# Local attention in a float32 transformer: one group of sums over the values, transposes of q and k ahead of the product with wo, low parts of q and k ahead of the residual

**Profiler page.** How to read it: one execution, slowest core, us unless ns; L and a number is a source line. 1 busy time by engine, 2 the same in 40 slices (tenths; PEclk the granted TensorE clock), 3 DMA queues, 4 the chain that set the end, 5 groups by cost and what they waited for, 6 DMA issues and landing times. The chain is left out here.

```text
span 1814.5 us, 34723 instructions; the slowest of 8 cores (1803.3 to 1814.5 us)
## 1 busy us (share of the span) xinstructions
PE 1494.2 (82%) x12526; PEld 1115.8 (61%) x12526; DVE 1269.1 (70%) x3191; ACT 1003.7 (55%) x2447; POOL 479.1 (26%) x649
## 2 busy tenths in 40 slices
PE   4698885769999799699997986799999966876767
PEld 2366774347787699577876885444444434765657
DVE  3774997569998565599885665388888815853854
ACT  3312430658878554488885442247777743852663
POOL 1262852054453000454540002100000014402310
PEclk9798896889999899899998997869999987988898
DMA  4000100021000100210001002412222102011000
GB/s 106 24 24 18 33 5 1 1 61 35 21 13 6 34 19 1 61 30 25 13 6 29 25 24 82 149 49 72 61 62 71 40 1 82 4 52 61 20 8 15
DMA packets 42858, 65.38 MB, mean 36 GB/s; under 512 B 8426, under 2 KB 26496, under 8 KB 41024
## 3 DMA queue, kind: packets, MB, share of 16 engines
q1 hardware_dynamic: 41472, 62.04, 11.8%
q0 software_dynamic: 288, 0.79, 0.2%
q10 hardware_dynamic: 928, 0.34, 0.1%
HBM read 51.78 MB, written 8.52 MB: 33 GB/s over the span
## 5 line engine op out<-in xcount | busy, mean ns | idle before, releaser
L2243 DVE TENSOR_REDUCE ah_mpart<-ah_ps_m 128x1 f32<-128x1024 f32 x192 | 228.2, 1217 | 54.0 <-PE ah_ps_m L2283 53.9
L2204 ACT ACTIVATE ah_pm<-ah_ps_s 128x512 f32<-128x512 f32 x384 | 204.6, 597 | 60.4 <-PE ah_ps_s L2301 56.0
L1329 POOL TENSOR_TENSOR wa_turned<-wa_by_cos,wa_by_sin 128x1024 f32<-128x1024 f32 x43 | 102.2, 2377 | 281.7 <-DVE wa_by_sin L1444 281.7
L2283 PE MATMUL ah_ps_m<-ah_k_st,ah_q_st 48*128 48x512 f32 x384 | 154.6, 482 | 26.0 <-DVE ah_mpart L2243 14.8
L1380 ACT ACTIVATE wa_pr<-wa_pr,wa_nmx 128x256 f32<-128x256 f32 x336 | 167.0, 509 | 7.8 <-DVE wa_nmx L1492 6.2
L2301 PEld LDWEIGHTS ah_ps_s<-ah_q_st,ah_k_st 50*128 50x128 f32 x512 | 82.7, 191 | 95.4 <-ACT ah_pm L2204 77.0
L2301 PE MATMUL ah_ps_s<-ah_q_st,ah_k_st 50*128 50x512 f32 (+1 forms) x512 | 137.6, 380 | 3.3 <-DMA ah_q_st<-ah_m2T 1.1
L1321 POOL TENSOR_TENSOR wa_rn<-wa_ssm,consts 128x16 f32<-128x16 f32 x43 | 126.7, 2946 | 3.6
L1398 ACT ACTIVATE wa_pT<-wa_ps_p 128x512 f32<-128x512 f32 x168 | 92.2, 597 | 61.0 <-PE wa_ps_p L1600 61.0
L1486 DVE CUSTOM_DVE_ANT_0 wa_pr<-wa_ps_s,wa_mask 128x256 f32<-128x256 f32 x336 | 121.8, 419 | 4.1 <-PE wa_ps_s L1651 3.8
L1600 PE MATMUL wa_ps_p<-identity,wa_pr 128*128 128x128 f32 x672 | 102.8, 288 | 23.0 <-ACT wa_pr L1389 17.4
(11 more groups left out here) (294 smaller groups left out, 4427.1 us busy)
## 6 DMA issues: line engine op xcount, KB each, us to landing
lw_stage<-in_l_w_dram SPq DMA_DIRECT2D x36, 256.0 KB, 3.5
ah_k_st<-k_parts SPq DMA_DIRECT2D x32, 256.0 KB
lw_stage<-in_l_wqkv_dram SPq DMA_DIRECT2D x24, 256.0 KB, 3.1
wa_table_in<-in_l_table_all_dram SPq DMA_DIRECT2D x32, 128.0 KB
k_parts<-ai_parts SPq DMA_DIRECT2D x16, 256.0 KB
ah_k_st<-k_parts SPq DMA_DIRECT2D x32, 128.0 KB
ah_q_st<-q_parts SPq DMA_DIRECT2D x32, 96.0 KB
late<-inner SPq DMA_DIRECT2D x42, 63.5 KB
```

The lines of the kernel that those rows point to most:

```text
L1329: nc.gpsimd.tensor_tensor(turned[:, :, :], by_cos[:, :, :], by_sin[:, :, :], ALU.add).then_inc(sum_done, 1)
L2204: nc.scalar.activation(pm[:, i % RING * COLS:(i % RING + 1) * COLS], ps_s[i % 3][:, :], ACT.Exp, scale=DF ** -0.5).then_inc(p_ready, 1)
L2243: nc.vector.reduce_max(mpart[:, u, i // 2, i % 2:i % 2 + 1], ps_m[i % 2][:, :, :].rearrange("p a k -> p (a k)"), AX_X).then_inc(max_done, 1)
L2283: mm = nc.tensor.matmul(ps_m[i // 2 % 2][:, i % 2, :], q_st[MAX_ROWS, u, t * P:(t + 1) * P].bitcast(F32R), k_st[MAX_ROWS, u, ch * COLS:(ch ...
```

**Starting point.**

| what | value |
|---|---|
| time, median of 3 runs | 1830.98 us (1821.72 to 1831.82) |
| the profiled execution's own time | 1816.31 us |
| its span, slowest core (all cores) | 1814.5 us (1803.3 to 1814.5) |
| PE busy | 1494.2 us, 82% |
| DVE busy | 1269.1 us, 70% |
| ACT busy | 1003.7 us, 55% |
| POOL busy | 479.1 us, 26% |
| PE, transposes of the probabilities (L1600) | 102.8 us, x672 |
| PE, sums over values (L1619) | 92.9 us, x1344 |
| ACT, copies of the transposed probabilities (L1398) | 92.2 us, x168 |

**Reference program.**

```python
h = shift_token(x)                      # second half of the channels from the token before
q, k, v = split(h @ wqkv)               # 8 heads of 64
q, k = l2norm(q) * qs, l2norm(k) * ksc
q, k = rotary_xpos(q, k)
sim = einsum('bhwid,bhwjd->bhwij', bq * 8, bk)   # window w against windows w-1 and w
attn = softmax(where(mask, -max, sim))
out = einsum('bhwij,bhwjd->bhwid', attn, bv)
x = x + o @ wo
```

**Patch.** Sums over values: the two groups of pairs become one. Pairs 0 and 1 are no longer summed at the end of the step of L_ATT, but together with pairs 2 and 3 a step later, and `pT` has four slots in place of two. On TensorE the transposes of q and k come ahead of the product with wo. On VectorE the low parts of q and k (`cut_qk`) come ahead of the residual. `hT` has three slots in place of four. The diff, with the changes of the slot index of `hT` left out:

```diff
-        hT = [sb(f"hT_{part}", [P, 4, KD, P + 4], F32R) for part in ("high", "low")]
+        hT = [sb(f"hT_{part}", [P, 3, KD, P + 4], F32R) for part in ("high", "low")]
...
-        pT = sb("pT", [P, 2, 4, P])
+        pT = sb("pT", [P, 4, 4, P])
...
                 def turned_h(n, u):
                     act.wait_ge(h_turned, n + 1)
-                    wait_reuse(act, v_done, n, 3)
+                    wait_reuse(act, v_done, n, 2)
...
                             act.wait_ge(p_turned, (n - skip) * 4 + j + 1)
-                            wait_reuse(act, pv_done, (n - skip) * 4 + j, 2)
-                            nc.scalar.activation(pT[:, j % 2, :, :], ps_p[j % 2][:, :].rearrange("p (j t) -> p j t", j=4),
+                            wait_reuse(act, pv_done, n - skip, 1, 4)
+                            nc.scalar.activation(pT[:, j, :, :], ps_p[j % 2][:, :].rearrange("p (j t) -> p j t", j=4),
                                                  ACT.Identity).then_inc(pT_ready, 1)
...
-                                 (L_LATE, residual), (L_QK, cut_qk), (L_ATT, invert_sums(1)), (L_ATT, normalise_second),
+                                 (L_QK, cut_qk), (L_LATE, residual), (L_ATT, invert_sums(1)), (L_ATT, normalise_second),
...
-                def weigh(*js):
-                    def stage(n, u):
-                        if js[0] == 0:
-                            pe.wait_ge(v_ready, n + 1)
-                            wait_reuse(pe, oT_low, n - skip, 1)
...
-                        for j in js:
-                            pe.wait_ge(pT_ready, (n - skip) * 4 + j + 1)
...
+                def weigh(n, u):
+                    pe.wait_ge(v_ready, n + 1)
+                    wait_reuse(pe, oT_low, n - skip, 1)
...
+                    for j in range(4):
+                        pe.wait_ge(pT_ready, (n - skip) * 4 + j + 1)
...
                     (L_PROJ, project(0, ps_qk[0], q_done)), (L_ATT, scores(0)), (L_LATE, turn_p(2, 3)),
-                    (L_TURN, turn_h), (L_PROJ, project(1, ps_qk[1], k_done)), (L_LATE, weigh(2, 3)),
+                    (L_TURN, turn_h), (L_PROJ, project(1, ps_qk[1], k_done)), (L_LATE, weigh),
                     (L_ATT, scores(1)), (L_PROJ, project(2, ps_hv, v_done)), (L_ATT, turn_p(0, 1)),
-                    (L_LATE, times_wo), (L_QK, turn_qk), (L_ATT, weigh(0, 1))])(pe)
+                    (L_QK, turn_qk), (L_LATE, times_wo)])(pe)
```

More of the change, by code:

```diff
@@ L1343, in turned_h @@
                     act.wait_ge(h_turned, n + 1)
-                    wait_reuse(act, v_done, n, 3)
-                    nc.scalar.activation(hT[0][:, u, :, 1:P + 1], ps_hv[:, 0:D].rearrange("p (k t) -> p k t", k=KD),
+                    wait_reuse(act, v_done, n, 2)
+                    nc.scalar.activation(hT[0][:, n % 3, :, 1:P + 1], ps_hv[:, 0:D].rearrange("p (k t) -> p k t", k=KD),
                                          ACT.Identity).then_inc(hT_high, 1)
-                    nc.scalar.activation(hT[0][:, (u + 1) % 4, 1, 0:1], ps_hv[:, 2 * P - 1:2 * P],
+                    nc.scalar.activation(hT[0][:, (n + 1) % 3, 1, 0:1], ps_hv[:, 2 * P - 1:2 * P],
                                          ACT.Identity).then_inc(hT_high, 1)
@@ L1418, in h_low @@
                     dve.wait_ge(hT_high, n * 2 + 2)
[L1419 to L1422, removed]
+                    nc.vector.tensor_tensor(hT[1][:, n % 3, :, 1:P + 1], ps_hv[:, 0:D].rearrange("p (k t) -> p k t", k=KD),
+                                            hT[0][:, n % 3, :, 1:P + 1], ALU.subtract).then_inc(hT_low, 1)
+                    nc.vector.tensor_tensor(hT[1][:, (n + 1) % 3, 1, 0:1], ps_hv[:, 2 * P - 1:2 * P],
+                                            hT[0][:, (n + 1) % 3, 1, 0:1], ALU.subtract).then_inc(hT_low, 1)
                 def o_low(n, u):
@@ L1551, in stage @@
                         add_products(nc, out[:, :], [
-                            (hT[a][:, u, k, 1 - k:1 - k + P], wqkv[b][:, (3 * k + i) * IN:(3 * k + i + 1) * IN])
+                            (hT[a][:, n % 3, k, 1 - k:1 - k + P], wqkv[b][:, (3 * k + i) * IN:(3 * k + i + 1) * IN])
                             for k in range(KD) for a, b in PARTS_OF]).then_inc(done, 1)
@@ L1603, in turn_p @@
                     return stage
-                def weigh(*js):
-                    def stage(n, u):
-                        if js[0] == 0:
-                            pe.wait_ge(v_ready, n + 1)
-                            wait_reuse(pe, oT_low, n - skip, 1)
-                        low, high, _ = key_slots(n)
-                        windows = (n, n) if n == 0 else (n, n - 1) if n % 3 == low else (n - 1, n)
-                        for j in js:
-                            pe.wait_ge(pT_ready, (n - skip) * 4 + j + 1)
[L1615 to L1623, removed]
+                def weigh(n, u):
+                    pe.wait_ge(v_ready, n + 1)
+                    wait_reuse(pe, oT_low, n - skip, 1)
+                    low, high, _ = key_slots(n)
+                    windows = (n, n) if n == 0 else (n, n - 1) if n % 3 == low else (n - 1, n)
+                    for j in range(4):
+                        pe.wait_ge(pT_ready, (n - skip) * 4 + j + 1)
+                        for slot in range(2):
+                            vs = windows[slot] % 4 if n or slot == 0 else 3
+                            for e in range(2):
+                                hd = 2 * j + e
+                                last = nc.tensor.matmul(ps_o[DL * e:DL * e + DL, j * P:(j + 1) * P],
+                                                        v[:, vs, hd * DL:(hd + 1) * DL], pT[:, j, 2 * e + slot, :],
+                                                        start=(slot == 0), stop=(slot == 1))
+                        last.then_inc(pv_done, 1)
                 def times_wo(n, u):
```

**Estimate beforehand.** The prediction took a loop through TensorE, ScalarE and VectorE to bound the local attention step. A cost of 0.85 us a step over some 36 full steps made 31 us, so 1861 us, range 1825 to 1880.

**Outcome.** New time over old: 1.0111, so slower.

The changed kernel takes 1846.21 us (median of 11 runs, 1841.44 to 1879.47) against 1821.84 us for the kernel before (11 runs beside them, 1816.76 to 1833.44). The ratio is 1.0111, with a 95% interval of 1.0088 to 1.0134: about 20 us slower. The longest, 1879.47 us, is one execution in which all cores show a lower granted TensorE clock (0.84 to 0.88), and the ratio leaves it out. The profiled execution took 1843.31 us, with a span of 1841.5 us.

The account below looks back on a forecast made before the run.

Parts of the forecast that it names:

- The loop through three engines: Local attention: a 13.33 us step runs as a loop through TensorE, ScalarE and VectorE, from scores back to scores.
- The block of sums: TensorE's 32 matmuls in one block end 1.09 us later, 0.41 slack; ScalarE stalls about 0.68 us ahead of normalising.
- The residual: On VectorE, 0.42 us moved behind the wait for the high part of q; delays second normalising and TensorE up to 0.42 us.
- The sum: Local attention: 0.85 us a step over some 36 full steps of the 42 tiles, 31 us slower in all.
- The term of the size: Cost of one local attention step: 0.68 to 1.1 us, say 0.85.
- that of the count: Local attention steps that pay the cost: some 36 full steps of the 42 tiles.
- The earlier transposes: Transposes of q and k come earlier on TensorE, but VectorE's 0.82 us wait for the high part of q should stay.
- The other side: TensorE's order sets the step; a 0.37 us gap closes, 21 us gained, 1810 us; faster by over 1% given 0.17.

**Why the prediction was right, and where its sum was off.**

The forecast was slower, 1861 us within 1825 to 1880; the kernel took 1846.21, 20 us over the kernel before where 31 had been forecast. The main cause of the measured loss is the one group of 32 sums over values on TensorE: ScalarE waits for it ahead of the high part of o, up to 0.58 us a step. Made alone in the kernel before, it cost 0.88% (0.54 to 1.22) of the changed kernel's 1.11%; with the sums in two groups again and the rest of the change kept, the loss was 0.06% (-0.24 to 0.36).

**The loop through three engines.** The prediction read the step as a loop: first scores, exponentials, the high part of o, normalising, transposes, second exponentials, low parts of q and k, scores again. That held. There are two kinds of full steps: in those with a load of weights VectorE also writes the low part of a piece of weights. In a step without one, from the first scores to ScalarE's high part of o it was 4.87 us and is 5.81; from there to the low part of k it was and is 7.21, with ScalarE never idle up to the high part of k; from there to the next first scores it was 1.10 and is 0.73. In 140 us TensorE's busy time fell from 139.07 to 130.33 us. A TensorE busy in 99% of a stretch did not alone set the step: with the residual alone moved behind the low parts of q and k, a change on VectorE, the steps with loads of weights went from 13.33 to 13.66 us. The Trainium skill, in "Trainium Kernel Development and Optimization", section Performance Expectations, calls matmul busy time a bad measure of how close a kernel is to its roofline, since matmuls are pipelined. No run here measures that distance.

**The block of sums.** Forecast: it ends 1.09 us later, 0.41 of that is slack, ScalarE stalls for 0.68 inside the loop. The mechanism held. The block is 1.97 us where the group in its place took 1.09. With the sums alone in one group ScalarE waits 0.6 us for it in steps without loads, and the high part of o comes 0.70 us later behind the first scores (4.86 to 5.56); with loads it is 0.51 (5.05 to 5.56). What the sum put at nothing is what the move gives back. The other 16 sums no longer stand ahead of the first scores on TensorE, which now come 0.74 us behind the start of the low part of k in place of 1.10. These 0.36 us leave a cost of 0.34 us in steps without loads (13.17 to 13.51) and 0.17 in those with (13.33 to 13.50). The forecast had read a wait of 0.37 us for the low part of k there; but that part had been written 0.41 us ahead of the scores (853.28 and 853.69), while TensorE was still at its projection of q (last product from 853.37), so its own row held them.

With the projection of k moved ahead of the first scores and the block left whole, the wait for the block is gone and the steps without loads went from 13.75 to 13.27 us. With ScalarE's high part of o moved behind its normalising, the wait is gone too, but they only went to 13.67: ScalarE's copy of v then waits for TensorE's projection of the values, 8.29 us behind the first scores, where the stalled ScalarE reached that copy at 8.37. TensorE's own row is a second path right behind the first.

**The residual.** Forecast: up to 0.42 us on top, through the second normalising and with it TensorE. That held: with the sums in one group it cost 0.24 us in every step (13.51 to 13.75), all of it between the first scores and the high part of o (5.56 to 5.80), where TensorE's transposes of the second half wait 0.30 us for normalised probabilities. With two groups it cost 0.33 us in steps with loads and nothing without.

**The sum.** 0.85 us a step over 36 full steps was 31 us. Measured: 0.42 us with loads (13.33 to 13.75) and 0.58 without (13.17 to 13.75), over the two attentions of 16 tiles, which gave 8.9 and 7.6 us; those over 6 tiles, counted as full steps in the forecast, gave 1.5 and 0.1. The term of the size was about 1.5 to 2 times too large, for the 0.36 us given back, and that of the count too large by some ten steps. One term was missed: the first full step, 1.6 us in the second attention. The rest of the growth, about 4 us between the attentions in the median core, was not followed up. That the total came within 15 us owes something to these errors, which go both ways.

**The earlier transposes.** The forecast gave them nothing, since ScalarE is still in its exponentials. With the sums in one group and the residual first, the steps are the same with and without them (13.51 and 13.50). With two groups, the steps without loads are 0.1 us shorter (13.06 against 13.16).

**The other side.** It was that TensorE's order sets the step and that a gap of some 0.37 us closes. A gap of that size did close, the 0.36 us ahead of the first scores. But the same move lengthened the way from the first scores to the high part of o by 0.70 us, and by 0.51 with loads.

**What to carry to other kernels.**

Cut the step where the loop passes from one engine to another, here at the first scores, the high part of o and the low part of k, and compare the legs before and after. Moved work costs in the leg in which it lands and gives back in the leg that it leaves; a sum needs both terms. Before a stall is priced or taken away, look for the second path behind it: here TensorE's own row was only 0.08 us shorter. An idle time that a trace puts down to an engine is that engine's only if its work ended just then; check the end of that work. Split a stage into its kinds of steps before a price is multiplied: a row that binds with a weight load in it need not bind without.

**What the runs showed of the hardware that was not expected.**

In the first full step of the second attention the changed kernel's TensorE lost its clock. Its matmuls and windows (columns as in the tables of windows above), core 0:

```profile
778.92 0.39 PE L1648 MATMUL wa_ps_s<-wa_kT_high,wa_qT_high 64*128 64x256 f32 x2 [2.30 <-DVE wa_kT_low L1473]
```

```profile
776.00:779.00 3.00, 0.70 (x5) 0.27 (x3) 1.38 (x4) 3.00 (x9) 2.92 (x3) 1.00 0.00 0
779.00:782.00 3.00, 3.00 (x23) 2.87 (x24) 3.00 (x12) 1.11 (x3) 2.32 (x2) 0.70 0.00 0
782.00:785.00 3.00, 3.00 (x23) 2.25 (x24) 2.96 (x9) 2.43 (x11) 0.00 (x0) 0.73 0.45 134
```

After an idle wait of 2.30 us the granted clock was 0.70 and 0.73 in the two stretches behind it, part of them at 1.2 in place of 2.4 GHz (matmuls of 512 columns 0.42 us apart in place of 0.23). In the kernel before, the first group of sums filled that place, the wait was 1.09 us and the clock stayed at 1.00. With the projection of k there it was 0.90 us, the clock stayed at 1.00 and the step took 13.91 us in place of 15.51.

All eight cores show the long step there (15.43 to 15.54 us). But the wait does not always cost the clock. In the first full step of the first attention, cores 2, 3 and 4 of the changed kernel waited as long and kept it; core 2:

```profile
406.42 0.39 PE L1648 MATMUL wa_ps_s<-wa_kT_high,wa_qT_high 64*128 64x256 f32 x2 [2.30 <-DVE wa_kT_low L1473]
```

```profile
406.00:409.00 3.00, 2.58 (x25) 2.35 (x26) 2.96 (x12) 1.50 (x4) 2.83 (x2) 1.00 0.00 0
409.00:412.00 3.00, 3.00 (x39) 2.37 (x39) 2.96 (x11) 2.54 (x12) 0.00 (x0) 1.00 0.45 131
```

Their step took 14.22 us, as in the kernel before (14.20). So the 1.6 us go with the clock, and not with the wait or the block alone. What decides whether it falls is not shown. The Trainium skill, "TensorE: Matmul & The Clock Gate", Part 1, names an idle state of the engine at half the clock. The second attention agrees with it; the three cores in the first did not fall to it.

In the first attention some cores ran several steps at a granted clock of 0.81, between the two levels: cores 4 and 5 before, cores 0, 1, 6 and 7 in the changed kernel, in one profile each. Of the same dies, cores 6 and 7 before and cores 2 and 3 in the changed kernel stood at 1.00 in those steps. The Trainium skill, "TensorE: Matmul & The Clock Gate", Part 1, tells of a limiter that takes a whole die to 13/16 of the full clock when three of its cores run dense matmuls. The rows' 0.81 agrees with the level; two cores of a die at 1.00 beside two at 0.81 do not agree with the whole die. Whether the change makes it likelier, two profiles can't tell.
